# Row maxima sent through a scratch row in memory and a broadcasting DMA; bias and mask added by VectorE in PSUM

### Which function is being tuned?

```python
idx = jnp.clip(rel + MAX_REL, 0, NUM_BUCKETS - 1)      # MAX_REL = 16
bias = jnp.transpose(rel_table[idx], (2, 0, 1))
scores = jnp.einsum('bhtd,bhsd->bhts', q, k) * scale + bias[None]
scores = jnp.where(causal[None, None], scores, -inf)
w = softmax(scores)
out = jnp.einsum('bhts,bhsd->bhtd', w, v)
```

### What was edited?

The identity matmuls that spread the maxima, and the copy out of PSUM, go. SyncE writes each half of `max16` to a scratch row in memory (1024 float16 values whose order in memory is not that in the tile, so that each value is a run of 2 bytes) and reads it back broadcast to 64 partitions. The three bias matmuls of a band go too; VectorE adds one float32 band to the scores in PSUM, and exp waits for that. At the start, one VectorE operation over the bands takes the place of splitting them into three parts.

```diff
+        def write_max(sp, i, h, half):
+            sp.wait_ge(m16_ready, at(i, h, 2, half + 1))
+            row = max_dram[h % 2, 1024 * half:1024 * half + 1024].rearrange("(t p) -> p t", p=P)
+            sp.dma_start(row, m16[:, NT // 2 * half:NT // 2 * half + NT // 2], allow_slow_non_contiguous=True).then_inc(max_out[half], 16)
+        def spread_max(sp, i, h, half):
+            sp.wait_ge(max_out[half], 16 * (2 * i + h + 1))
+            if h:
+                sp.wait_ge(st_ready, at(i, h - 1, NG, 1))
+            row = max_dram[h % 2:h % 2 + 1, 1024 * half:1024 * half + 1024]
+            sp.dma_start(mb[h % 2][D:P, 1024 * half:1024 * half + 1024], row.to_broadcast([D, 1024])).then_inc(mb_done[half], 16)
...
         def fetch(sp, i, h, more=True):
             shuffle(sp, i, h, 0)
+            write_max(sp, i, h - 1, 1)
             if more:
...
                 load_w(sp, i, h + 1)
             shuffle(sp, i, h, 1)
+            spread_max(sp, i, h - 1, 1)
             load_v(sp, i, h)
+            write_max(sp, i, h, 0)
+            spread_max(sp, i, h, 0)
...
-                last = pe.matmul(o, sc[p][:, keys], mb[p][:, q0:q0 + w], start=False, stop=col not in bands)
-                if col in bands:
-                    n, b0 = bands[col]
-                    for k in range(PARTS):
-                        part = bias_parts[:, k, bass.ds(i * 2 + h, 1), b0:b0 + n].rearrange("p o n -> p (o n)")
-                        last = pe.matmul(st[b][:, col:col + n], idb[:], part, start=False, stop=k == PARTS - 1)
+                last = pe.matmul(o, sc[p][:, keys], mb[p][:, q0:q0 + w], start=False, stop=True)
...
+        def add_bands(v, i, h, g):
+            v.wait_ge(st_ready, at(i, h, NG, g + 1))
+            bias = bias_keys[:, bass.ds(i * 2 + h, 1), :]
+            own = [col for col, n, b0 in band_regions(g) if b0 == 0]
+            beside = [col for col, n, b0 in band_regions(g) if b0 == P]
+            for col in beside:
+                s = st[g % 2][:, col:col + MAX_REL]
+                last = v.tensor_tensor(s, s, bias[:, :, P:BAND].rearrange("p o n -> p (o n)"), ALU.add)
+            if own:
+                s = st[g % 2][:, own[0]:own[0] + 512].rearrange("p (o n) -> p o n", o=2)[:, :, 0:BAND]
+                last = v.tensor_tensor(s, s, bias.to_broadcast([P, 2, BAND]), ALU.add)
+            last.then_inc(band_done, 1)
...
         def exps(act, i, h, g):
-            act.wait_ge(st_ready, at(i, h, NG, g + 1))
+            if g in BANDED:
+                act.wait_ge(band_done, at(i, h, len(BANDED), banded_through(g)))
+            else:
+                act.wait_ge(st_ready, at(i, h, NG, g + 1))
...
             elif engine == "dve":
+                if here and s in BANDED:
+                    add_bands(eng, i, h, s)
...
             shuffle(sp, 0, 0, 0)
             shuffle(sp, 0, 0, 1)
             sp.wait_ge(v_lo, len(DVE_V))
             sp.wait_ge(v_lo_pool, len(POOL_V))
             load_v(sp, 0, 0)
+            write_max(sp, 0, 0, 0)
+            spread_max(sp, 0, 0, 0)
             fetch(sp, 0, 1)
```

More of the change, by code:

```diff
@@ L80, in band_regions, with banded_through @@
     return out
+BANDED = [g for g in range(NG) if band_regions(g)]
+def banded_through(g):
+    return sum(1 for x in BANDED if x <= g)
 def max_items(tiles):
@@ L100 @@
 NR = 4
-PARTS = 3
 MAX_AT = 2
@@ L104 @@
 PEEL = 7
-BANK_USES = {1: ("proj", 1, 3), 4: ("mb", 0, 2), 6: ("mb", 0, 3), 10: ("mb", 1, 0), 11: ("mb", 1, 1),
-             14: ("proj", 2, 0), 18: ("proj", 2, 1), 19: ("proj", 2, 2)}
+BANK_USES = {1: ("proj", 1, 3), 14: ("proj", 2, 0), 18: ("proj", 2, 1), 19: ("proj", 2, 2)}
 ODD_USES = {7: ("tr", 0, 0), 13: ("tr", 0, 1), 16: ("tr", 0, 2)}
@@ L121, in slot_items @@
     return [(head, n) for n in ITEMS_AT[(s - MAX_AT) % NG]] if head < heads else []
-FIRST_USES = [("proj", 0, c) for c in range(NC4)] + [("mb", 0, 0), ("mb", 0, 1)] + [("proj", 1, c) for c in range(3)]
-_after = {-1: [("proj", 0, 0)], 1: [("proj", 0, 1)], 5: [("proj", 0, 3)], 3: [("proj", 0, 2), ("scales", 0, 0)], 7: [("x", 0, 0)], 11: [("bias", 0, 0)], 14: [("parts", 0, 0)], 16: [("parts", 0, 1)]}
+FIRST_USES = [("proj", 0, c) for c in range(NC4)] + [("proj", 1, c) for c in range(3)]
+_after = {-1: [("proj", 0, 0)], 1: [("proj", 0, 1)], 5: [("proj", 0, 3)], 3: [("proj", 0, 2), ("scales", 0, 0)], 7: [("x", 0, 0)], 11: [("bias", 0, 0)], 14: [("parts", 0, 0)]}
 for _n in range(PRE_ITEMS):
     _after.setdefault(12 + _n // 2 if _n < NM0 else 17 + 15 * (_n - NM0) // (PRE_ITEMS - NM0), []).append(("max", 0, _n))
-for _v, _use in ((20, ("mb", 0, 0)), (22, ("mb", 0, 1)), (25, ("proj", 1, 0)), (27, ("proj", 1, 1)), (29, ("proj", 1, 2))):
+for _v, _use in ((25, ("proj", 1, 0)), (27, ("proj", 1, 1)), (29, ("proj", 1, 2))):
     _after.setdefault(_v, []).append(_use)
@@ L136 @@
     PREPARATION += ([("v", 0, _n)] if _n >= 0 else []) + _after.get(_n, [])
-assert [e for e in PREPARATION if e[0] in ("proj", "mb")] == FIRST_USES
+assert [e for e in PREPARATION if e[0] == "proj"] == FIRST_USES
 assert sum(e[0] == "max" for e in PREPARATION) == PRE_ITEMS
@@ L164, in layer_kernel @@
 def layer_kernel(nc, x, wq, wk, wv, wp, bp, rel_table, w_gate, w_up, w_down, out):
+    max_dram = nc.dram_tensor("max_scratch", (2, T), F16, kind="Internal").ap()
     band_dram = nc.dram_tensor("band_scratch", (2, H, P * (BAND + 1)), F32, kind="Internal").ap()
@@ L186, in layer_kernel @@
         v16 = vo[:].rearrange("p h n -> p (h n)").bitcast(F16).rearrange("p (h t w) -> p h t w", h=H, w=VW)
-        bias_parts = sb("bias_parts", [P, PARTS, H, BAND], BF16)
+        bias_keys = sb("bias_keys", [P, H, BAND])
         bias_max = sb("bias_max", [P, H, BAND], BF16)
@@ L257, in layer_kernel @@
         wk_all = vs[1][:].bitcast(F32)[:, 0:H * D]
-        band_keys = [hf[:, 2048:2048 + H // 2 * BAND], on[:].rearrange("p t c -> p (t c)")[:, 0:H // 2 * BAND]]
         masks = pf[:, H * BAND + H * D:H * BAND + H * D + BAND].bitcast(BF16)
@@ L275, in layer_kernel @@
         bmax_ready, xbp_ready = sem("bmax_ready"), sem("xbp_ready")
-        keys_in, key_parts = sem("keys_in"), sem("key_parts")
+        keys_in, bkey_ready, band_done = sem("keys_in"), sem("bkey_ready"), sem("band_done")
         v_ready, v_hi, v_copied, v_lo, v_lo_pool = (sem(n) for n in ("v_ready", "v_hi", "v_copied", "v_lo", "v_lo_pool"))
@@ L288, in layer_kernel @@
         mxt_ready = sem("mxt_ready")
-        mb_ready, mb_done = sem("mb_ready"), sem("mb_done")
+        max_out, mb_done = ([sem(f"{n}{half}") for half in range(2)] for n in ("max_out", "mb_done"))
         st_ready, exp_done, hi_done, lo_done = sem("st_ready"), sem("exp_done"), sem("hi_done"), sem("lo_done")
@@ L359, in misc_free @@
                 pe.wait_ge(qk_lo, at(i, h, NC4, c + 1))
-            elif kind == "mb":
-                pe.wait_ge(mb_done, at(i, h, NC4, c + 1))
             else:
@@ L403, in max_fill @@
             last.then_inc(mx_filled, 1)
[L405 to L412, removed]
         def scores(pe, i, h, g):
@@ L418, in scores @@
                 pe.wait_ge(exp_done, at(i, h, NG, g - 1))
-            pe.wait_ge(mb_done, at(i, h, NC4, c // 2 + 1))
-            bands = {col: (n, b0) for col, n, b0 in band_regions(g)}
+            pe.wait_ge(mb_done[c // 4], 16 * (2 * i + h + 1))
             for j, col, w in tiles:
@@ L473, in qk_high @@
             act.activation(t_hi[:, 512 * c:512 * c + 512], misc[:, 0:512], ACT.Copy, scale=s_p if h else s_q).then_inc(qk_hi, 1)
[L475 to L479, removed]
         def keep_out(v, i, h, c):
@@ L545, in max_combine @@
             if h:
-                v.wait_ge(mb_ready, at(i, h - 1, NC4, 2 * half + 2))
+                v.wait_ge(max_out[half], 16 * (2 * i + h))
             v.tensor_scalar(m16[:, rows], mxt[:, rows], 2.0 ** -21, None, ALU.mult, ALU.max, accum_out=mx_top[:]).then_inc(m16_ready, 1)
@@ L580, in slot @@
                     misc_free(eng, i, use_before(u, heads))
-                    {"proj": project, "mb": spread_max, "tr": turn_out}[use[0]](eng, i, use[1], use[2])
+                    {"proj": project, "tr": turn_out}[use[0]](eng, i, use[1], use[2])
                 if old(LAG):
@@ L609, in slot @@
                 if use:
-                    {"proj": qk_low, "mb": keep_max, "tr": keep_out}[use[0]](eng, i, use[1], use[2])
+                    {"proj": qk_low, "tr": keep_out}[use[0]](eng, i, use[1], use[2])
         def beside_last_head(engine, eng, u):
@@ L774, in _ @@
             sp.dma_start(bands_in.rearrange("p (h c) -> p h c", h=H), tiles[1].rearrange("h p c -> p h c")).then_inc(band_in, 16)
[L775 to L778, removed]
+            sp.dma_start(bias_keys[:], tiles[0].rearrange("h p c -> p h c")).then_inc(keys_in, 16)
             shuffle(sp, 0, 0, 0)
@@ L792, in _ @@
                 fetch(sp, 0, h, more=h + 1 < H)
+            write_max(sp, 0, H - 1, 1)
+            spread_max(sp, 0, H - 1, 1)
             o = out[0].rearrange("(q t p) c -> q p t c", p=P, t=4)
@@ L977, in _ @@
```

(17 more changed lines are left out.)

### What did one profiled run look like?

The page is one execution under the profiler, slowest core; times in us unless marked ns, Lnnn a source line. Parts: engine busy times, 40 slices in busy tenths (PEclk is TensorE's granted clock), DMA queues, the critical chain, the costliest instruction groups (busy, mean ns, idle before and its releaser), DMA issues.

```text
span 962.2 us, 28976 instructions
## 1 busy us (share of the span) xinstructions
PE 847.6 (88%) x11847; PEld 666.9 (69%) x11847; DVE 698.5 (73%) x1388; ACT 656.5 (68%) x836; POOL 690.2 (72%) x440
## 2 busy tenths in 40 slices
PE   3637899999999999999999999999999998868463
PEld 2213588887878788888888887878788887535342
DVE  3658677877777777768777877777777768578875
ACT  2524788788887878788878788887878787423220
POOL 3434688879887888888788879888888899414332
PEclk9877999999999999999999999999999999989866
DMA  7750403030302111121303030302111100000000
GB/s 161 93 148 1 119 19 94 2 92 3 93 11 84 38 57 39 57 60 35 92 3 93 3 92 3 93 14 81 38 57 36 58 2 2 2 0 1 11 12 22
DMA packets 41165, 46.14 MB, mean 48 GB/s; under 512 B 13964, under 2 KB 26188, under 8 KB 41036
## 3 DMA queue, kind: packets, MB, share of 16 engines
q1 hardware_dynamic: 39808, 43.69, 17.5%
q10 hardware_dynamic: 1228, 0.59, 0.2%
HBM read 7.16 MB, written 3.42 MB: 11 GB/s over the span
## 4 chain that ended last, share of the span: by engine, by line
PE 66%; DVE 17%; issue 5%; DMA 4%; POOL 3%; SPq 3%; ACT 1%; DVEq 0%; ACTq 0%; POOLq 0%
PE max_scores L390 11%; PE scoresT L425 9%; PE scoresT L426 9%; PE out_acc L452 7%; PE out_acc L457 7%; PE out_acc L455 6%; PE scoresT L431 4%; PE misc L375 4%; DVE max_parts L537 4%; DMA band_scratch<-band_rows 3%; POOL probs_parts L518 2%; DVE score_operands L479 2%; PE misc L410 2%; PE misc L465 2%; DVE probs L737 1%
## 5 line engine op out<-in xcount | busy, mean ns | idle before, releaser
L518 POOL TENSOR_TENSOR probs_parts<-probs,probs_parts 128x1024 f16<-128x1024 f32 (+1 forms) x320 | 586.7, 1853 | 116.0 <-ACT probs_parts L497 113.9
L537 DVE TENSOR_REDUCE max_parts<-max_scores 128x1 f32<-128x512 f32 (+2 forms) x576 | 373.3, 658 | 145.8 <-PE max_scores L390 80.2
L490 ACT ACTIVATE probs<-scoresT 128x1024 f32<-128x1024 f32 (+1 forms) x320 | 286.2, 894 | 140.4 <-PE scoresT L431 74.3
L497 ACT ACTIVATE probs_parts<-probs 128x1024 f16<-128x1024 f32 (+1 forms) x320 | 295.1, 923 | 0.0
L425 PE MATMUL scoresT<-score_operands 128*128 128x256 f16 (+1 forms) x1152 | 272.9, 267 | 1.3 <-issue 1.3
L426 PE MATMUL scoresT<-score_operands 128*128 128x256 f16 (+1 forms) x1152 | 273.1, 267 | 0.0
L452 PE MATMUL out_acc<-v_head,probs_parts 128*128 128x65 f16 x2176 | 235.3, 192 | 4.7 <-POOL probs_parts L518 1.9
L390 PE MATMUL max_scores<-score_operands 128*128 128x512 f16 (+3 forms) x640 | 213.9, 351 | 26.4 <-DVE max_parts L537 14.5
L455 PE MATMUL out_acc<-v_head,probs_parts 128*128 128x65 f16 x2176 | 235.6, 192 | 0.0
L457 PE MATMUL out_acc<-v_head,probs_parts 128*128 128x64 f16 x2176 | 235.1, 194 | 0.0
L452 PEld LDWEIGHTS out_acc<-v_head,probs_parts 128*128 128x128 f16 x2176 | 205.4, 98 | 23.5 <-issue 7.3
(11 more groups left out here) (162 smaller groups left out, 861.1 us busy)
## 6 DMA issues: line engine op xcount, KB each, us to landing
v_head<-v_then_out SPq DMA_DIRECT2D x16, 520.0 KB, 4.4
score_operands<-qk_hi SPq DMA_DIRECT2D x32, 256.0 KB, 3.3
score_operands<-qk_hi SPq DMA_DIRECT2D x64, 128.0 KB, 3.1
score_operands<-qk_lo SPq DMA_DIRECT2D x64, 128.0 KB, 3.0
band_scratch<-band_rows SPq DMA_DIRECT2D x2, 1160.0 KB, 21.2
probs<-band_scratch SPq DMA_DIRECT2D x1, 1152.0 KB, 6.3
out_dram<-probs SPq DMA_DIRECT2D x4, 256.0 KB, 2.2
probs_parts<-band_scratch SPq DMA_DIRECT2D x1, 576.0 KB, 7.7
```

What stands on the lines that cost most here:

```text
L490: act.activation(pr[:, g % NR, 0:n], st[g % 2][:, 0:n], ACT.Exp, scale=exp_scale).then_inc(exp_done, 1)
L497: act.activation(ph[g % 4][:, 0:n], pr[:, g % NR, 0:n], ACT.Copy).then_inc(hi_done, 1)
L518: pool.tensor_tensor(pl[g % 4][:, 0:n], pr[:, g % NR, 0:n], ph[g % 4][:, 0:n], ALU.subtract).then_inc(lo_done, 1)
L537: v.tensor_reduce(dst, src, AX.X, ALU.max).then_inc(mx_reduced, 1)
```

### What were the times without the change?

| | |
|---|---|
| median of 3 runs | 962.69 us (961.3 to 965.08) |
| profiled execution | 963.96 us, span 962.2 us |
| busy, whole span | PE 847.6, DVE 698.5, ACT 656.5, POOL 690.2 us |
| busy in 300 to 500 us | PE 196.70, DVE 150.54, ACT 161.02, POOL 167.00 of 200 us |
| busy in 75 to 100 us | PE 20.26, DVE 21.02, ACT 15.62, POOL 13.29 of 25 us |
| granted TensorE clock | 1.00 in 300 to 500 us, 0.82 in 75 to 100 us |
| chain that ended last | PE 66%, DVE 17%, issue 5%, DMA 4%, POOL 3%, SPq 3% |

### What was expected?

The prediction took TensorE, busy 98% in the steady part, as the limit. It added 16 x 0.4 us for the heads and 2 us for the start, about 8 us more: 971 us, 8 times in 10 between 925 and 1008.

### Faster or slower?

New time over old: 1.2662, so slower.

The changed kernel takes 1219.76 us (median of 4 runs, 1216.09 to 1224.08) against 963.63 us before: a ratio of 1.2662, 95% interval 1.2606 to 1.2719, so 256 us more. The forecast was 971 us.

What follows compares the result with a forecast made beforehand.

Steps and rivals of the forecast that it cites:

- That the write costs by its number of runs: Write of a maxima half: 1,024 runs of 2 bytes, priced from the query-weight loads at about 6.7 us.
- That the write costs only what waits for it: Before group 6, write and read take 9.7 us or more with 5.8 left; TensorE waits about 4.5 us each head.
- That TensorE sheds 4.3 us a head: Per head TensorE drops bias matmuls (2.9 and 0.5 us) and spreading (0.9 us); 69 us in 16 heads.
- That an addition ahead of exp fits into the lead of the scores: VectorE swaps four copies a head for some 15 additions; it has room, and the scores lead by two groups.
- That the start costs about 2 us net: At the start, write and read behind the first value load cost about 10 us; shorter bias preparation returns about 8.
- The other side: 922 us, if a run cost half: If 2-byte runs take half as long, the wait is some 1.5 us a head; faster by over 0.5% had 0.37.
- Two terms of the sum: Net loss of 0.4 us in each of 16 heads, and a wait of some 1.5 us with half-cost runs.
- a slim majority: Chance 0.53 for the whole kernel slower by over 0.5%, against 0.37 faster and 0.10 within 0.5%.

### Why was the prediction wrong?

**The main cause.** The writes of the maxima, 1,024 runs of 2 bytes to neighbouring addresses, end 13 to 16 us after their issue, and until they end they hold up transfers of the core that have nothing to do with them. Moving the bias bands to VectorE, the other half of the change, by itself brings the kernel to 932.1 us. With 32 such writes added to that, and nothing reading what they write, it took 1184.3 us; with the same runs 512 bytes apart, 933.0 us. So of the 288 us by which the changed kernel lies above 932.1, the writes alone make 252.

**That the write costs by its number of runs: the step that failed.** The forecast put the write at 6.7 us, from loads of 2,048 runs of 256 bytes (11.9 us) and 128 runs (2.2 us). That priced a run, and left out where the runs go. In the changed kernel the packets are gone about 2 us after the issue, and the end is told at 13.2 and 15.8 us in the head shown. With runs of 16 bytes in the same 2 KB the end came after 1.8 us and the changed kernel took 951.7 us, 268 less; with runs of 2 bytes apart nothing was held up. That the neighbouring writes are done one after another in memory fits all of this, but no run shows it by itself; which piece of memory they share, and from what distance on they no longer do, was not tried.

**That the write costs only what waits for it: failed too.** The forecast followed one wait: maxima, write, read, the first group of scores that uses the second half. That wait is real; TensorE stood 10.9 us there a head in the mean, against 4.5 forecast. But in the head shown VectorE has a second stop, of 6.6 us, during a write whose data no one needs yet, and with nothing waiting for the data at all the kernel lost 252 us all the same. Two things show what is held up. The five shuffle transfers issued behind a write moved at 17 to 35 GB/s while it was pending, against 252 and 304 GB/s in the kernel before. And VectorE and ScalarE stood idle for something outside the program, 157.7 us in the changed kernel and 307.2 us with the writes that nothing reads; the kernels without neighbouring runs of 2 bytes (before, with the bands alone, with runs of 16 bytes, with the runs apart) have no such idle time. In the stop shown both engines started again 15.8 us after the write's issue, and the one packet on the DMA engines meanwhile was of the instruction queue. That an instruction load cannot report its end before the older writes of the same DMA engine have ended is the reading that fits; it is argued from these rows, not isolated. The Trainium skill ("DMA: Bandwidth & Descriptors", section "Queues, rings and completion order") says that a transfer's semaphore increment lands only after every earlier write from that DMA engine, across its queues. The trace fits that, with the 15.8 us. The same page of the Trainium skill (section "Rules for kernel authors") has a non-contiguous last dimension lowered to one descriptor per element. The packets agree, 1,040 in the 2 us of one write of 1,024 runs. Its section "Specifications" gives read-modify-write below 512 bytes. With runs of 2 bytes 512 bytes apart no loss was measured (933.0 against 932.1 us), so that rule by itself does not give this cost.

**What comes on top of a stop.** After the stop of 11.3 us TensorE returned at a granted clock of 0.50 and had a mean of 0.90 in the 3 us after the first 3. Over 300 to 500 us the granted clock averaged 0.86 where it had been 1.00. Part of that low clock falls in the stops themselves, but the work between them was slower too: a score matmul took 282 ns in the mean, 267 before.

**That TensorE sheds 4.3 us a head: right in kind, worth less.** The bias matmuls were 3.4 us of it. With the bands alone moved to VectorE a head took 43.7 us in place of 45.1, a gain of 1.4: TensorE, no longer so far ahead of the others, idled 7.35 us in 200 where it had idled 3.30. That an addition ahead of exp fits into the lead of the scores was right; that kernel is 31 us faster.

**That the start costs about 2 us net: small and near.** The shorter bias preparation gives 13.6 us, not 8: the first score matmul came at 93.1 us with the bands alone, at 106.8 before. The write and read behind the first value load cost 18.2 us, not 10: in the changed kernel, with both, it came at 111.4.

**The other side: 922 us, if a run cost half.** With a write that ends in some 2 us the change took 951.7 us, 11 less than before but 20 more than with the bands alone. The read still stands behind five shuffle issues, and TensorE stood still 2.4 us for it in the head shown; at the start the first score matmul came at 100.2 us, 7.1 later than with the bands alone. So even with a quick write this way of spreading the maxima is the slower one.

Two terms of the sum do not follow from its own figures: a stop of 4.5 us less the 4.3 us shed is 0.2 us a head, not 0.4, and half of 6.7 us off the stop leaves 1.2 us, not 1.5. Neither matters beside the loss. The forecast had the direction, on a slim majority and only in part for the reason it gave, and the place of the first stop. Its size was 8 us where 256 were measured.

### What carries over to other kernels?

Before sending a small vector through memory, look at where its runs land: write whole runs of a partition, or keep single elements apart, but do not scatter elements side by side into a few hundred bytes. A DMA whose data no one waits for is not free until it has ended; look at when its completion is told, not at when its packets are gone, and look for stops of engines that the program does not explain in just that time. And try the two halves of a change apart: here one gave 31 us, and the other hid it.

### What did the runs show of the hardware?

- A write of 2 KB as 1,024 neighbouring runs of 2 bytes had its packets over within about 2 us of its issue and ended 13.2 and 15.8 us after it (two writes of one head); as 128 runs of 16 bytes a write ended after 1.8 us.
- 32 such writes, read by nothing, made a kernel 252 us longer (932.1 to 1184.3 us); 512 bytes apart they cost nothing measurable (933.0 us).
- Behind a pending write, five other transfers of the same queue moved at 17 to 35 GB/s with the DMA engines 0.69 to 1.00 busy; without it the same five, with the value load behind them, went at 252 and 304 GB/s.
- During a pending write VectorE and ScalarE stopped together for 8.69 and 7.64 us, and started again 15.8 and 15.9 us after its issue.
